# Query copies on ScalarE and a fused last normalisation on VectorE in a two-layer kernel

## The chip, the core and the metric

The kernel runs on one core of a Trainium2 chip. The metric is device microseconds (us) of one execution, from a few runs of the same program. TensorE multiplies matrices into PSUM, VectorE and ScalarE do elementwise work and read PSUM, GpSimd does elementwise work on SBUF alone, and SyncE issues the transfers. Each engine works through its own list of instructions in order and waits on semaphores that the others raise.

## What is computed

The input x is (2, 2048, 256) in float32. Two layers follow each other, each with a modulated normalisation ahead of it and a gated residual behind it; the parts that matter here, cut from the reference:

```python
h = _layernorm(x) * (1 + ca) + sa
x = x + ga * attn(h)          # q, k, v, gated state of 16 x 16 per head, then an MLP
h = _layernorm(x) * (1 + cb) + sb
x = x + gb * ffn(h)           # sigmoid encoder, router, 8 experts, sigmoid decoder

# attn: per head and time step
state = state * dt + gt * (kt outer vt)
yt = qt . state
y = y @ Wproj.T
y + square(relu(rms_norm(y) @ Wfc.T)) @ Wcp.T

# the end of ffn
rates = sigmoid(moe_out @ c2s_w + c2s_b)
dec = sigmoid(rates @ dec_w + dec_b)
(dec - mean) * rsqrt(var + 1e-05) * ln_g + ln_b
```

The recurrence is done in chunks of 32 time steps, as products of small matrices.

## The kernel before

The 4096 rows are eight blocks of 512, taken in turn from the two batches. For each block the first layer is a chain of parts whose names begin with G, the rest (the MLP of the first layer and the second layer) a chain whose names begin with F, X, Y and Z. The program is nine steps: step n emits the G parts of block n and the other parts of block n-1, so seven steps hold both. Four lists written out by hand, `ORDER_PE`, `ORDER_ACT`, `ORDER_DVE` and `ORDER_POOL` (lines 307 to 330), say in which order each engine emits the parts; `steps` (line 335) walks through them. What an engine does for a part stands in its `emit`. Waits count semaphores: `done(table, n, name)` is the count at which the named sub-step of block n is finished.

The parts that matter, in a step's order:

- F1a to F3a: the MLP. TensorE makes `fc` (8 groups) and `cp`, ScalarE the relu and its square (lines 832, 836), VectorE the square again and the difference (lines 1078, 1083), since every float32 operand is split in a rounded part and a rest.
- G0 to G2: normalisation of block n, transposes (G1), then q, the hidden layer of the gate, and k, v (G2a, G2b). ScalarE copies q from PSUM to `qs` (line 764). The PSUM banks of q are written again by kv2 and kv3 of G2b.
- F4: transposes of the second normalisation; ScalarE lines 840, 843, VectorE line 1119.
- G3: gates and kT. ScalarE makes `df`, `gt`, `dt` and copies kT (lines 770 to 777). VectorE runs two scans (line 1039). GpSimd makes `Qx`, the two masked copies of `qs` (line 1247), then `BA` (line 1254) and `Vx` (line 1257).
- F5a, F5b: the encoder, two of four columns each: TensorE `enc`, ScalarE a sigmoid and a copy (lines 851, 855), VectorE the rest (line 1123).
- G5: ScalarE spreads the scans' ends to `px` (line 782); VectorE multiplies `qs` by the scans (line 1045). `px` is read much later, by VectorE's scan of line 1065.
- G6a, G6b: TensorE line 523, VectorE four scans (line 1052). F6: the router's input, TensorE line 443 again, ScalarE line 858. F7 to F9: the router (VectorE lines 1130 to 1166). GQ: the chunk scores, from `Qx` and `kT` (TensorE line 537).
- X, Y, Z with the number of an expert: spread of its weight and first layer (X), relu and rest (Y), second layer (Z). Between them GU, GI, GJ are the state update, the inner part and the state's part of block n on TensorE (lines 562, 577, 596); ScalarE line 793 takes GU from PSUM, VectorE line 1065 scans the state.
- F20, F21: the decoder's two layers (ScalarE 899, 901 and 905, VectorE 1127). G11, G13, G14: output projection of block n and its copies (ScalarE 810, 815, 820, VectorE 986).
- The end of F21b: VectorE takes the statistics of `dec` (lines 1195, 1200), GpSimd makes `rstd2` and then, for all blocks but the last, normalises in three passes, (dec - mean) * rstd, times `gscale`, plus `x1` (lines 1290, 1294, 1297), and SyncE stores. For the last block VectorE does these passes (lines 1205, 1211, 1214).

Of the kernel before, what the change touches and what calls it, by code (L numbers as in the profile page):

```python
# [66 lines left out]
G_ACT = ["hT0", "xh0", "hT1", "xh1", "m1s", "q0", "q1", "df0", "df1", "gt", "dt", "kT0", "kT1", "pend", "U", "Sm", "carry", "yT0", "yT1", "y2a", "y2b", "sq"]  # L67
G_DVE = ["stats", "mv", "xn", "xl0", "xl1", "kv0", "kv1", "kv2", "kv3", "P0", "P1", "qP",
         "D0", "D1", "D2", "D3", "A0", "A1", "A2", "A3", "S", "yl0", "yl1"]
G_POOL = ["var", "rstd", "dz", "Qx", "B0", "B1", "B2", "B3", "V0", "V1", "V2", "V3", "Ks0", "Ks1", "Ks2", "Ks3"]  # L70
# [15 lines left out]
    + ["mTl"] + [f"ral{m}" for m in range(4)] + ["stats3", "mv3"]  # L86
F_POOL = ["var", "rstd", "x1b", "var3", "rstd3", "dn", "g3", "out"]
# [7 lines left out]
def build(nc, x, w_d, c_d, s_d, v_d, a_d, e_d, n_d, p_d, out):  # L95
# [3 lines left out]
    with ctx:  # L99
# [320 lines left out]
        def _(pe):  # L420
# [46 lines left out]
            def emit(part, n, b):  # L467
# [442 lines left out]
        def _(dve):  # L910
# [70 lines left out]
            def emit(part, n, b):  # L981
# [210 lines left out]
                if part == "F21b":  # L1192
# [9 lines left out]
                    if last_block(n):  # L1202
                        dve.wait_ge(f_pool, done(F_POOL, n, "rstd3"))
                        for i in range(NT):
                            last = V.tensor_scalar(dec[:, i, :], dec[:, i, :], mv2[:, i, 0:1], rstd2[:, i:i + 1],
                                                   ALU.subtract, ALU.mult)
                        last.then_inc(end_dve, 1)
                        dve.wait_ge(end_dve, 1)
                        for a in range(2):
                            t_ = slice(2 * a, 2 * a + 2)  # L1210
                            V.tensor_tensor(dec[:, t_, :], dec[:, t_, :], gscale[b][:, :].unsqueeze(1).to_broadcast([P, 2, C]),
                                            ALU.mult).then_inc(end_dve, 1)
                            dve.wait_ge(end_dve, 2 * a + 2)
                            V.tensor_tensor(res[:, t_, :], dec[:, t_, :], x1[:, t_, :], ALU.add).then_inc(end_dve, 1)
# [4 lines left out]
        def _(pool):  # L1219
# [15 lines left out]
            def emit(part, n, b):  # L1235
# [45 lines left out]
                if part == "F21b":  # L1281
# [3 lines left out]
                    if last_block(n):  # L1285
                        return
                    pool.wait_ge(f_pool, done(F_POOL, n, "rstd3"))
                    carry_wait(nc.gpsimd)
# [79 lines left out]
```

## Time and profile before

| | |
|---|---|
| runs shown, us | 985.3, 985.63, 994.73 (median 985.63) |
| the profiled execution, us | 991.33, span 989.5 |
| mean granted TensorE clock | 0.931 of full speed |
| busy: TensorE, VectorE, ScalarE, GpSimd | 86%, 69%, 49%, 28% of the span |

A profile is one execution, taken by the hardware profiler. A row of a timeline is one instruction, or several of one kind in a row, with its start in us from the span's start, its duration and, in brackets, the idle time of its engine before it and what ended that. The granted clock is TensorE's, in parts of 2.4 GHz; 0.50 is 1.2 GHz. Matmuls are pipelined, so their durations overlap.

### The profile page before, as it was taken

The numbers are of one execution on the slowest core, as the hardware profiler recorded it, in microseconds if no ns is written. First come the engines' busy times: TensorE is split into PE (matmuls) and PEld (weight loads), VectorE is DVE, ScalarE is ACT, GpSimd is POOL, SyncE is SP. The second block draws the span as 40 slices with busy tenths as digits, with TensorE's granted clock in tenths as the row PEclk, the third lists the DMA queues.
The fourth block names the chain that finished last, engine by engine and source line by source line (L and its number), as shares of the span: only waits on it lengthen the run. The fifth ranks groups of instructions, "written<-read, shape, count | busy, mean of one in ns | idle before, by whom it ended". The sixth has DMA issues, their size and how long they took to land.

```text
span 989.5 us, 31052 instructions
## 1 busy us (share of the span) xinstructions
PE 849.1 (86%) x13840; PEld 655.1 (66%) x13888; DVE 686.5 (69%) x1206; ACT 484.6 (49%) x910; POOL 278.3 (28%) x278
## 2 busy tenths in 40 slices
PE   3964897999889997999889998999888997996594
PEld 3654774688567974688567975688566974685343
DVE  3565677858776679758785778758775778746383
ACT  1320444664645554663654554663554554662452
POOL 2410044024700643034700652034600653023000
PEclk9975899999989999999998997999989998998788
DMA  6022000001000000001000000001000000000000
GB/s 272 1 72 87 1 22 2 5 2 43 1 4 4 22 22 3 5 2 43 2 4 3 23 22 3 4 2 43 1 4 4 22 1 3 4 2 22 0 1 22
DMA packets 11477, 19.81 MB, mean 20 GB/s; under 512 B 848, under 2 KB 9296, under 8 KB 11216
## 3 DMA queue, kind: packets, MB, share of 16 engines
q1 hardware_dynamic: 11344, 17.83, 5.3%
q8 instruction: 108, 1.77, 0.8%
q14 instruction: 25, 0.20, 0.1%
HBM read 13.63 MB, written 4.19 MB: 18 GB/s over the span
## 4 chain that ended last, share of the span: by engine, by line
PE 64%; ACT 14%; DVE 13%; issue 8%; DMA 1%; POOL 0%; SPq 0%; POOLq 0%; ACTq 0%; DVEq 0%
PE pf L443 9%; PE pf L444 8%; PE pf L445 8%; PE pf L685 3%; PE pg L443 3%; PE pg L577 3%; PE pg L444 3%; PE pg L445 3%; PE pf L701 3%; PE pf L686 3%; DVE R L1123 2%; PE pf L702 2%; PE pg L596 2%; PE pg L562 2%; DVE Ux L1039 2%
## 5 line engine op out<-in xcount | busy, mean ns | idle before, releaser
L359 POOL TENSOR_TENSOR idle<-K 128x1 f32<-128x1 f32 x39 | 13.0, 333 | 648.7 <-DVE mv L1200 451.3
L443 PE MATMUL pf<-W_hi,R 128*128 128x256 f32 x384 | 110.1, 287 | 2.1 <-DVE R L1127 1.9
L1182 DVE SCALAR_TENSOR_TENSOR xn<-pf,W,h2T 128x512 f32<-128x512 f32 x128 | 90.5, 745 | 29.6 <-ACT h2T L883 22.9
L890 ACT ACTIVATE R<-xn 128x512 fp32r<-128x512 f32 x128 | 80.0, 630 | 59.9 <-DVE xn L1182 52.0
L444 PE MATMUL pf<-W_lo,R 128*128 128x256 f32 x384 | 107.7, 281 | 0.0
L445 PE MATMUL pf<-W_hi,R 128*128 128x256 f32 x384 | 107.6, 280 | 0.0
L1190 DVE SCALAR_TENSOR_TENSOR R<-xn,R 128x512 fp32r<-128x512 f32 x128 | 85.5, 689 | 7.6 <-ACT R L890 3.0
L443 PEld LDWEIGHTS pf<-W_hi,R 128*128 128x128 f32 x384 | 72.3, 188 | 8.1 <-DVE R L1127 4.0
L832 ACT ACTIVATE h2T<-pf 128x512 f32<-128x512 f32 x64 | 38.3, 598 | 78.0 <-PE pf L445 76.4
L443 PE MATMUL pf<-R,W_hi 128*128 128x512 f32 (+1 forms) x128 | 56.3, 440 | 22.1 <-DVE R L1123 16.9
L444 PEld LDWEIGHTS pf<-W_lo,R 128*128 128x128 f32 x384 | 72.2, 188 | 1.8
L445 PEld LDWEIGHTS pf<-W_hi,R 128*128 128x128 f32 x384 | 72.6, 189 | 0.0
L1078 DVE TENSOR_TENSOR kT<-h2T 128x512 f32<-128x512 f32 x64 | 50.1, 783 | 22.9 <-ACT h2T L832 22.9
L1083 DVE TENSOR_TENSOR R<-kT,R 128x512 fp32r<-128x512 f32 x64 | 63.9, 998 | 2.6 <-PE pf L445 0.4
L577 PE MATMUL pg<-BA,Vx 32*32 32x32 f32 x4096 | 44.8, 206 | 18.5 <-issue 9.9
L685 PE MATMUL pf<-R,W 128*128 128x512 f32 x128 | 56.4, 441 | 2.4 <-DVE R L1190 2.2
L443 PE MATMUL pf<-YH,WF 128*128 128x512 f32 x128 | 52.2, 408 | 4.3 <-issue 4.3
L444 PE MATMUL pf<-R,W_hi 128*128 128x512 f32 (+1 forms) x128 | 53.7, 419 | 1.8 <-issue 1.8
L445 PE MATMUL pf<-R,W_lo 128*128 128x512 f32 (+1 forms) x128 | 53.9, 421 | 1.1 <-issue 1.1
L1123 DVE TENSOR_TENSOR R<-xn,R 128x512 fp32r<-128x512 f32 x32 | 32.3, 1043 | 32.4 <-ACT R L855 32.4
L701 PE MATMUL pf<-R,E 128*128 128x512 f32 x128 | 54.6, 426 | 0.0
L702 PE MATMUL pf<-R,E 128*128 128x512 f32 x128 | 53.7, 419 | 0.0
(206 smaller groups left out, 2185.6 us busy)
## 6 DMA issues: line engine op xcount, KB each, us to landing
xin<-x SPq DMA_DIRECT2D x8, 512.0 KB, 3.7
out<-x SPq DMA_DIRECT2D x7, 512.0 KB, 3.0
Qx<-s SPq DMA_DIRECT2D x1, 1024.0 KB, 7.1
h2T<-v SPq DMA_DIRECT2D x2, 512.0 KB, 7.9
x<-v SPq DMA_DIRECT2D x2, 512.0 KB, 8.5
BA<-a SPq DMA_DIRECT2D x1, 832.0 KB, 8.7
K<-c SPq DMA_DIRECT2D x1, 687.0 KB, 5.2
Sx<-p SPq DMA_DIRECT2D x1, 512.0 KB, 8.9
```

Source lines behind the costliest of these rows:

```text
L443: mm(out_, a, b, start=start, stop=False, skip_group_check=True)
L444: mm(out_, a, b_lo, start=False, stop=False, skip_group_check=True)
L445: return mm(out_, a_lo, b, start=False, stop=stop, skip_group_check=True)
L577: last = mm(pg[c][d_, (NT * h + i) * CH:(NT * h + i + 1) * CH], Vx[s_, i, 4 * h + j, 2 * a:2 * a + 2, :].rearrange("p a d -> p (a d)"), BA ...
L685: mm(pf[3][:, :], we2[:, m, e, :], Rr(q % 3), start=(q == 0), stop=False, skip_group_check=True)
L701: mm(pf[1 + m][:, :], we1[:, e, cols], c1, start=True, stop=False, skip_group_check=True)
L702: mm(pf[1 + m][:, :], we1[:, e, cols], c2, start=False, stop=True, skip_group_check=True).then_inc(f_pe, 1)
L890: A(Rr(q % 3), whole[:, q % 2, :], ACT.Relu).then_inc(f_act, 1)
L1083: V.tensor_tensor(Rr(4 + m % 4), square[:, m % 2, :], R[:, m % 4, :], ALU.subtract).then_inc(f_dve, 1)
L1123: V.tensor_tensor(Rr(4 + m), whole[:, m % 2, :], R[:, m, :], ALU.subtract).then_inc(f_dve, 1)
L1182: V.scalar_tensor_tensor(whole[:, q % 2, :], pf[1 + q % 2][:, :], w("eb1")[:, q:q + 1], spc[:, e % 2, :], ALU.add, ALU.mult).then_inc(f_dv ...
L1190: V.scalar_tensor_tensor(Rr(3 + q % 2), whole[:, q % 2, :], 0.0, R[:, q % 3, :], ALU.max, ALU.subtract).then_inc(f_dve, 1)
```

## The change

It does three things.

1. ScalarE makes the masked query copies `Qx` from q's PSUM banks, two behind each `qs` copy, in G2a; GpSimd's four operations on `qs` are gone. kv2 and kv3 wait for `Qx0` and `Qx1` instead of q0 and q1; VectorE's G5 waits for q1.
2. The last normalisation is two fused VectorE passes of four operations, in all blocks: (dec - mean) * gscale, then times rstd plus `x1`. GpSimd keeps the making of `rstd2`. SyncE's store waits for VectorE. In the last block each half of the output is stored behind two of the second pass's operations.
3. All four lists are new.

The diff without the lists:

```diff
-G_ACT = [..., "m1s", "q0", "q1", "df0", ...]
+G_ACT = [..., "m1s", "q0", "Qx0", "q1", "Qx1", "df0", ...]
-    + ["mTl"] + [f"ral{m}" for m in range(4)] + ["stats3", "mv3"]
-F_POOL = ["var", "rstd", "x1b", "var3", "rstd3", "dn", "g3", "out"]
+    + ["mTl"] + [f"ral{m}" for m in range(4)] + ["stats3", "mv3", "dg", "out"]
+F_POOL = ["var", "rstd", "x1b", "var3", "rstd3"]
...
             def store(n, t, b):
-                sp.wait_ge(f_pool, done(F_POOL, n, "out"))
+                sp.wait_ge(f_dve, done(F_DVE, n, "out"))
...
                 if part == "G2b":
-                    for i, bank, freed in ((0, 1, None), (1, 2, "m1s"), (2, 3, "q0"), (3, 0, "q1")):
+                    for i, bank, freed in ((0, 1, None), (1, 2, "m1s"), (2, 3, "Qx0"), (3, 0, "Qx1")):
...
                     if part == "GQ0":
-                        pe.wait_ge(g_pool, done(G_POOL, n, "Qx"))
+                        pe.wait_ge(g_act, done(G_ACT, n, "Qx1"))
...
                         A(qs[:, h, :], pg[bank][:, :], ACT.Copy).then_inc(g_act, 1)
+                        for a in range(2):
+                            last = A(Qx[:, h, a, :], pg[bank][:, :], ACT.Copy, scale=k("pair")[:, a:a + 1])
+                        last.then_inc(g_act, 1)
...
                 if part == "G5":
-                    dve.wait_ge(g_pool, done(G_POOL, n, "Qx"))
+                    dve.wait_ge(g_act, done(G_ACT, n, "q1"))
...
-                    if last_block(n):
-                        dve.wait_ge(f_pool, done(F_POOL, n, "rstd3"))
-                        for i in range(NT):
-                            last = V.tensor_scalar(dec[:, i, :], dec[:, i, :], mv2[:, i, 0:1], rstd2[:, i:i + 1],
-                                                   ALU.subtract, ALU.mult)
...
+                    mine(F_DVE, n, "mv3")
+                    carry_wait(nc.vector)
+                    for i in range(NT):
+                        last = V.scalar_tensor_tensor(dec[:, i, :], dec[:, i, :], mv2[:, i, 0:1], gscale[b][:, :], ALU.subtract, ALU.mult)
+                    last.then_inc(f_dve, 1)
+                    dve.wait_ge(f_pool, done(F_POOL, n, "rstd3"))
+                    mine(F_DVE, n, "dg")
+                    carry_wait(nc.vector)
+                    for i in range(NT):
+                        last = V.scalar_tensor_tensor(res[:, i, :], dec[:, i, :], rstd2[:, i:i + 1], x1[:, i, :], ALU.mult, ALU.add)
+                        if last_block(n) and i % 2:
+                            last.then_inc(end_dve, 1)
+                    if not last_block(n):
+                        last.then_inc(f_dve, 1)
...
                 if part == "G3":
-                    pool.wait_ge(g_act, done(G_ACT, n, "q1"))
-                    carry_wait(nc.gpsimd)
-                    for h in range(2):
-                        for a in range(2):
-                            last = G.tensor_scalar(Qx[:, h, a, :], qs[:, h, :], k("pair")[:, a:a + 1], 0.0, ALU.mult, ALU.add)
-                    last.then_inc(g_pool, 1)
...
-                    for i in range(NT):
-                        last = G.tensor_scalar(dec[:, i, :], dec[:, i, :], mv2[:, i, 0:1], rstd2[:, i:i + 1],
-                                               ALU.subtract, ALU.mult)
-                    last.then_inc(f_pool, 1)
-                    pool.wait_ge(f_pool, done(F_POOL, n, "dn"))
-                    G.tensor_tensor(dec[:, :, :], dec[:, :, :], gscale[b][:, :].unsqueeze(1).to_broadcast([P, NT, C]),
-                                    ALU.mult).then_inc(f_pool, 1)
-                    pool.wait_ge(f_pool, done(F_POOL, n, "g3"))
-                    G.tensor_tensor(res[:, :, :], dec[:, :, :], x1[:, :, :], ALU.add).then_inc(f_pool, 1)
```

What the new lists move, at three places. Line numbers of the changed kernel are 3 higher between ScalarE's G2a and VectorE's F21b.

ScalarE between kT and the router's input, before:

```order
L777 ACTIVATE kT<-pg 128x512 x2
L782 ACTIVATE px<-Ux 128x32x16 x2
L851 ACTIVATE xn<-pf,W 128x512
L855 ACTIVATE R<-xn 128x512
...
L858 ACTIVATE cont<-pf,W 64x512
```

and now (the pair of rows 854 and 858 stands four times):

```order
L780 ACTIVATE kT<-pg 128x512 x2
L854 ACTIVATE xn<-pf,W 128x512
L858 ACTIVATE R<-xn 128x512
...
L785 ACTIVATE px<-Ux 128x32x16 x2
L861 ACTIVATE cont<-pf,W 64x512
```

The px copies of G5 have moved from ahead of F5a to behind F5b.

TensorE behind the last expert group (X8, which ends with line 707), before:

```order
L707 MATMUL pf<-R,W_lo 64x512
L596 MATMUL pg<-qs,Sm 32x32 x64
L443 MATMUL pf<-R,W_hi 128x512
...
L443 MATMUL pg<-WP,YH 128x256
...
L443 MATMUL pf<-W_hi,R 128x256
...
L724 MATMUL pf<-W_hi 128x256
```

and now:

```order
L707 MATMUL pf<-R,W_lo 64x512
L354 LDWEIGHTS K
L596 MATMUL pg<-qs,Sm 32x32 x32
L443 MATMUL pf<-R,W_hi 128x512
...
L596 MATMUL pg<-qs,Sm 32x32 x32
...
L596 MATMUL pg<-qs,Sm 32x32 x64
L443 MATMUL pf<-W_hi,R 128x256
...
L724 MATMUL pf<-W_hi 128x256
L443 MATMUL pg<-WP,YH 128x256
```

The first two GJ groups have come behind X8, the pairs of F20 (`R,W_hi`) stand between GJ groups, and the projection G13 (`WP,YH`) has moved behind F21 (`W_hi,R` and line 724), so that it is the last part of the step.

VectorE at the same place, now:

```order
L1177 TENSOR_TENSOR R<-pf,R 128x512
L1130 TENSOR_TENSOR R<-xn,R 128x512 x4
L989 TENSOR_TENSOR y2T<-pg,YH 128x8x64 x2
L1198 BN_STATS stat<-xn 128x6 x4
...
L1203 BN_AGGR mv<-stat 128x2 x4
...
L1208 SCALAR_TENSOR_TENSOR xn<-xn,mv,gscale 128x256 x4
...
L1214 SCALAR_TENSOR_TENSOR x<-xn,rstd,x 128x256 x4
L1081 TENSOR_TENSOR kT<-h2T 128x512
```

Before, the y2T rows stood ahead of the four subtractions of F20, and nothing stood between the statistics and the first product of F1.

## Rows read from the trace of the kernel before

**Rows 1.** Waits of TensorE, 677 to 792: total us, times, longest us.

```profile
PE pf L443 <- DVE R L1123: 2.4, 2, 2.2
...
PE pg L577 <- ACT Ux L793: 0.8, 1, 0.8
```

**Rows 2.** Chain of waits, 676 to 725: start us, us, engine, tile, line.

```profile
694.98 2.77 DVE Ux L1039 x2
...
698.89 1.18 ACT px L782
...
706.99 0.69 PE pf L443
```

**Rows 3.** VectorE's timeline, same step.

```profile
701.34 2.51 DVE L1123 TENSOR_TENSOR R<-xn,R 128x512 fp32r<-128x512 f32 x2 [3.60 <-ACT R L855]
703.78 2.13 DVE L1045 TENSOR_TENSOR qs<-qs,Ux 128x512 f32<-128x512 f32 x2
705.84 1.70 DVE L1123 TENSOR_TENSOR R<-xn,R 128x512 fp32r<-128x512 f32 x2
```

**Rows 4.** ScalarE's timeline, same step.

```profile
691.16 0.78 ACT L840 ACTIVATE h2T<-pf,modT 128x512 f32<-128x512 f32 x1 [5.46 <-PE pf L424]
...
695.00 1.11 ACT L777 ACTIVATE kT<-pg 128x512 f32<-128x512 f32 x2
697.84 2.23 ACT L782 ACTIVATE px<-Ux 128x512 f32<-128x512 f32 x2 [1.73 <-DVE Ux L1039]
699.94 0.70 ACT L851 ACTIVATE xn<-pf,W 128x512 f32<-128x512 f32 x1
...
709.85 0.68 ACT L858 ACTIVATE cont<-pf,W 64x512 f32<-64x512 f32 x1 [4.34 <-PE pf L445]
```

**Rows 5.** TensorE's timeline, same step.

```profile
689.13 0.39 PE L443 MATMUL pg<-A_hi,R 128*128 128x512 f32 x1
...
695.11 0.50 PE L443 MATMUL pf<-R,W_hi 128*128 128x512 f32 x1
...
700.82 1.88 PE L523 MATMUL pg<-BA,K 128*128 128x512 f32 x4
```

**Rows 6.** Windows: length, busy us (count) of PE, PEld, DVE, ACT, POOL, clock, DMA.

```profile
361.60:379.10 17.50, 15.00 (x65) 9.61 (x65) 13.08 (x15) 12.06 (x20) 15.26 (x14) 1.00 0.00 0
...
390.30:420.70 30.40, 28.61 (x977) 20.54 (x982) 24.32 (x34) 18.61 (x38) 0.00 (x0) 1.00 0.02 5
420.70:436.60 15.90, 15.08 (x223) 13.89 (x224) 6.64 (x16) 10.51 (x25) 0.00 (x0) 1.00 0.01 2
691.20:709.90 18.70, 16.22 (x65) 10.26 (x65) 14.20 (x15) 12.07 (x21) 15.87 (x16) 0.92 0.00 1
529.50:549.50 20.00, 17.69 (x224) 16.00 (x223) 6.72 (x16) 10.75 (x26) 0.00 (x0) 0.83 0.01 2
```

**Rows 7.** Groups by line: count, busy us, mean ns, idle before, releaser.

```profile
L596 PE MATMUL pg<-qs,Sm 32*32 32x32 f32 x2048 | 24.6, 199 | 11.5 <-issue 10.9 <-PE pg L577 0.2
...
L1127 DVE TENSOR_TENSOR R<-xn,R 128x512 fp32r<-128x512 f32 x32 | 22.1, 692 | 21.7 <-ACT R L901 21.7
...
L753 ACT ACTIVATE kv<-pg,modT 128x512 f32<-128x512 f32 x16 | 12.3, 770 | 16.1 <-PE pg L424 16.1
...
L764 ACT ACTIVATE qs<-pg 128x512 f32<-128x512 f32 x16 | 9.6, 598 | 12.2 <-PE pg L445 12.2
```

**Rows 8.** GpSimd's and VectorE's timelines, same step.

```profile
668.70 2.72 POOL L1297 TENSOR_TENSOR x<-xn,x 128x1024 f32<-128x1024 f32 x1
...
669.20 2.77 DVE L1083 TENSOR_TENSOR R<-kT,R 128x512 fp32r<-128x512 f32 x1
...
702.24 4.15 POOL L1257 TENSOR_TENSOR Vx<-kv,gt 128x256 f32<-128x256 f32 x4
```

**Rows 9.** VectorE's timeline at the end.

```profile
982.90 1.38 DVE L1205 TENSOR_SCALAR xn<-xn,mv,rstd 128x256 f32<-128x256 f32 x4 [1.63 <-POOL rstd L1233]
...
986.37 0.69 DVE L1214 TENSOR_TENSOR x<-xn,x 128x512 f32<-128x512 f32 x1
```

More of the change, by code:

```diff
@@ L66 @@
         "y2a", "y2b"]
-G_ACT = ["hT0", "xh0", "hT1", "xh1", "m1s", "q0", "q1", "df0", "df1", "gt", "dt", "kT0", "kT1", "pend", "U", "Sm", "carry", "yT0", "yT1", "y2a", "y2b", "sq"]
+G_ACT = ["hT0", "xh0", "hT1", "xh1", "m1s", "q0", "Qx0", "q1", "Qx1", "df0", "df1", "gt", "dt", "kT0", "kT1", "pend", "U", "Sm", "carry", "yT0", "yT1", "y2a", "y2b", "sq"]
 G_DVE = ["stats", "mv", "xn", "xl0", "xl1", "kv0", "kv1", "kv2", "kv3", "P0", "P1", "qP",
          "D0", "D1", "D2", "D3", "A0", "A1", "A2", "A3", "S", "yl0", "yl1"]
-G_POOL = ["var", "rstd", "dz", "Qx", "B0", "B1", "B2", "B3", "V0", "V1", "V2", "V3", "Ks0", "Ks1", "Ks2", "Ks3"]
+G_POOL = ["var", "rstd", "dz", "B0", "B1", "B2", "B3", "V0", "V1", "V2", "V3", "Ks0", "Ks1", "Ks2", "Ks3"]
 F_PE = ["fc0", "fc1"] + [s for m in range(6) for s in (f"fc{m + 2}", f"cp{m}")] + ["cp6", "cp7", "hT0", "hT1"] \
@@ L303, in build @@
         silu_bc = xn2[:, 2:4, :].rearrange("p a c -> p (a c)").rearrange("p (k b m) -> p k b m", k=2, b=2)
-        ORDER_PE = ["F1a", "G0a", "G0b", "F1b", "F2a", "F2b", "G1", "F3a", "F3b", "G2a", "G2b", "F4", "G3", "F5a",
[5 rows of a table removed]
-        ORDER_ACT = ["F1a", "G0a", "F1b", "F2a", "F2b", "F3a", "F3b", "G0b", "G1", "G2a", "G2b", "F4", "G3", "G5",
[5 rows of a table removed]
-        ORDER_DVE = ["F1a", "F1b", "G0a", "F2a", "G0b", "F2b", "G1", "G2a", "F3a", "F3b", "G2b", "F4", "G3", "F5a",
[5 rows of a table removed]
-        ORDER_POOL = ["F1a", "G0a", "F1b", "F2a", "G0b", "G1", "F2b", "F3a", "G2a", "F3b", "F4", "G2b", "F5a", "G3",
[5 rows of a table removed]
+        ORDER_PE = ["G0a", "F1a", "F1b", "F2a", "G0b", "F2b", "G1", "F3a", "G2a", "G2b", "F3b", "F4", "G3", "F5a",
[5 rows of a table added]
+        ORDER_ACT = ["G0a", "F1a", "G0b", "F1b", "F2a", "F2b", "G1", "F3a", "F3b", "G2a", "G2b", "F4", "G3", "F5a",
[5 rows of a table added]
+        ORDER_DVE = ["F1a", "F1b", "G0a", "F2a", "G0b", "F2b", "F3a", "G1", "G2a", "F3b", "G2b", "F4", "G3", "F5a",
[5 rows of a table added]
+        ORDER_POOL = ["F1a", "G0a", "F1b", "F2a", "G0b", "G1", "G2a", "F2b", "F3a", "G2b", "F3b", "F4", "F5a", "F5b",
[5 rows of a table added]
         PAIRS = {"F1a": (0, 1), "F1b": (2, 3), "F2a": (4, 5), "F2b": (6, 7), "F5a": (0, 1), "F5b": (2, 3),
@@ L414, in _ @@
             for a in range(2):
-                sp.wait_ge(end_dve, 2 * a + 3)
+                sp.wait_ge(end_dve, a + 1)
                 sp.dma_start(ov[1, SEQ // BLK - 1, :, 2 * a:2 * a + 2, :], res[:, 2 * a:2 * a + 2, :]).then_inc(stored, 16)
@@ L1201, in emit @@
                     last.then_inc(f_dve, 1)
-                    if last_block(n):
-                        dve.wait_ge(f_pool, done(F_POOL, n, "rstd3"))
-                        for i in range(NT):
-                            last = V.tensor_scalar(dec[:, i, :], dec[:, i, :], mv2[:, i, 0:1], rstd2[:, i:i + 1],
-                                                   ALU.subtract, ALU.mult)
-                        last.then_inc(end_dve, 1)
-                        dve.wait_ge(end_dve, 1)
-                        for a in range(2):
[L1210 to L1214, printed above, removed]
+                    mine(F_DVE, n, "mv3")
[12 more added lines that the diff above has]
+                        last.then_inc(f_dve, 1)
             steps(ORDER_DVE, emit)
@@ L1242, in emit @@
                 if part == "G3":
-                    pool.wait_ge(g_act, done(G_ACT, n, "q1"))
-                    carry_wait(nc.gpsimd)
-                    for h in range(2):
-                        for a in range(2):
-                            last = G.tensor_scalar(Qx[:, h, a, :], qs[:, h, :], k("pair")[:, a:a + 1], 0.0, ALU.mult, ALU.add)
-                    last.then_inc(g_pool, 1)
                     full = [P, HEADS, CH]
@@ L1284, in emit @@
                     rsqrt(mv2, rstd2, LN_EPS, F_POOL, f_pool, n, "var3")
[L1285 to L1288, printed above, removed]
-                    for i in range(NT):
-                        last = G.tensor_scalar(dec[:, i, :], dec[:, i, :], mv2[:, i, 0:1], rstd2[:, i:i + 1],
-                                               ALU.subtract, ALU.mult)
-                    last.then_inc(f_pool, 1)
-                    pool.wait_ge(f_pool, done(F_POOL, n, "dn"))
-                    G.tensor_tensor(dec[:, :, :], dec[:, :, :], gscale[b][:, :].unsqueeze(1).to_broadcast([P, NT, C]),
-                                    ALU.mult).then_inc(f_pool, 1)
-                    pool.wait_ge(f_pool, done(F_POOL, n, "g3"))
-                    G.tensor_tensor(res[:, :, :], dec[:, :, :], x1[:, :, :], ALU.add).then_inc(f_pool, 1)
             steps(ORDER_POOL, emit)
```

40 rows, old and new, of tables (ORDER_ACT, ORDER_DVE, ORDER_PE, ORDER_POOL) are left out of this document.

## The prediction

> **What bounds the kernel now.** I read the waits of TensorE first: in the sixth of the seven steps in which one block's G parts run beside the previous block's F parts, its largest wait on another engine is at line 443 for VectorE's line 1123, 2.4 us in two pieces, the longer 2.2 [rows 1]; the other six show the same 2.4. Next the chain of waits in that step [rows 2]: VectorE's two scans of line 1039 (694.98, 2.77 us), ScalarE's px copy of line 782, and later TensorE's matmul at 706.99; what lies between is on VectorE [rows 3]: line 1123, the product of line 1045, line 1123 again, one behind the other from 701.34. The reader should see why px stands in a chain that does not use its data. ScalarE's rows [rows 4] show kT done at 695.00 + 1.11 = 696.11, then a wait for the scans, px from 697.84 for 2.23, and only behind it, at 699.94, the sigmoid of line 851 whose result line 1123 needs. TensorE had begun the group that feeds this sigmoid at 695.11 [rows 5]. Last the stretches: in a step at full clock (granted 1.00) TensorE is busy 28.61 of 30.40 us in the expert phase and 15.08 of 15.90 around the step's end, against 15.00 of 17.50 from F4 to F6 [rows 6]. So a microsecond off that chain is a microsecond off the step, and one off GpSimd alone is nothing.
>
> **The px copy goes behind F5b.** ScalarE's list now has F5a, F5b, G5. The six matmuls from 695.11 end at about 696.7 (24 of them, 695.11 to 700.82, are 0.238 each [rows 5]). ScalarE is free at 696.11, so its sigmoid starts at 696.8, and VectorE 1.40 later, as from 699.94 to 701.34 now: 698.2, 3.1 us sooner. From there VectorE works as it does now, 2.51, 2.13 and 1.70 without a gap [rows 3], and is done 6.2 later, at 704.4. TensorE is through G6a at 700.82 + 1.88 = 702.7 [rows 5] and wants the third and fourth subtraction at 704.15 and 704.85; neither is late by over 0.1. F6 ends twelve matmuls after 702.7, at 705.7, and ScalarE's line 858, which now starts at 709.85, starts at 705.75. That is 4.1 us, but this step ran F6 partly at half clock (granted 0.92 over the stretch, 18.70 us); at full clock the stretch is 17.50 [rows 6] and becomes 14.55. I count 2.95 us, and 7 x 2.95 = 20.7. What follows (the four scans of line 1052, the router's F7 and F8) starts from the same two events and moves with them; px, then at about 702.9 to 705.1, is done before line 858 asks for ScalarE, and its reader, the scan of line 1065, is in the expert phase.
>
> **Qx on ScalarE.** Four copies from PSUM with a scale. Such a form is not in the trace; below it lies the plain copy, 598 ns, above it the 128x512 operation with scale and bias, 770 ns [rows 7]. I take 0.68, between them. Two follow each q copy. ScalarE is idle for 5.46 us before 691.16, so the second q copy ends at 685.70 now [rows 4] and the last Qx would end at about 685.7 + 4 x 0.6 = 688.1 to 685.7 + 4 x 0.8 = 688.9: hidden. The PSUM bank they hold is wanted by the matmul at 689.13 [rows 5], still later. Cost 0; without this cover it would be 2.7 us per step. On GpSimd the Qx operations stood ahead of BA (line 1254), which now starts when dt is there; TensorE wanted BA at 700.82 and had it, so this gives nothing by itself. VectorE's product of line 1045 waited for Qx too and was later than it anyway: nothing.
>
> **The last normalisation on VectorE.** Two passes of four 128x256 operations. Four of a similar kind in a row take 1.38 [rows 9], and the same number of elements as two-tensor operations of line 1127 takes 2 x 0.69 [rows 7]; with gaps I take 1.5 per pass. The first runs while GpSimd makes rstd (a wait of 1.63), so the end of the program, where VectorE now takes from 982.90 to 986.37 + 0.69 = 987.06 [rows 9], ends near 984.5: 2.5 us sooner. In the seven other blocks the passes stand between the statistics and line 1078 of the next step, 3.2 us in VectorE's way. The new TensorE list puts G13 (24 matmuls of 256 columns, 24 x 0.12 = 2.9 us at half of the 0.238 above) behind F21b, and G14 stands behind F21b on ScalarE; by my count VectorE is done 4.8 us after F21b's end and the first relu arrives 5.9 after it. So the passes are hidden, and the relu is late by some 0.8, of which 0.3 reaches TensorE. If G13 did not cover them, they would cost up to 3.2.
>
> **GpSimd leaves VectorE alone in F1.** Now the last addition on GpSimd (668.70, 2.72) holds a VectorE subtraction that starts at 669.20 for 2.77 us [rows 8], against 0.69 for this operation elsewhere [rows 7]. TensorE has no wait of size in that stretch, so I count nothing for its removal.
>
> **The moved lists.** In the expert phase GJ0 and GJ1 go out behind X8. All 2048 records of line 596 took 24.6 us with 11.5 idle before them [rows 7]; two of the 32 groups are 1.5 to 2.3. They come back in the next stretch, around F20a, so this sums to zero. New there: GJ0 alone (0.8) covers ScalarE's copy and VectorE's subtraction of the experts' result (0.60 + 0.69), a hole of some 0.6; and G13 no longer stands between F20b and F21a, which leaves up to 0.9 until the fourth subtraction of F20. In the expert phase VectorE's scan of line 1065 moves ahead of a subtraction that TensorE waits for, up to 1.5, in place of the wait for line 793 that exists today, 0.8 [rows 1]. Bounds per step: 0, if the holes fall into issue gaps that exist now; 1.9 with all of them. I take 0.8 with the late relu in it, nearer the lower end, since line 596 alone has 11.5 us of such gaps. 7 x 0.8 = +5.6.
>
> **Sum.** -20.7 + 5.6 - 2.5 = -17.6. The profiled execution took 991.33 us (span 989.5 and 1.8 around it) and would become 973.7. The median shown, 985.63, is 5.7 below it, which is of the size of the half-clock stretches: the F4-to-F6 stretch alone differs by 1.2 us between two steps [rows 6]. Against the median: **968 us**.
>
> **A rule against it.** VectorE's line 1123 took 1.25 each beside GpSimd's BA and its line 1045 1.07 beside Vx, instead of 0.69 [rows 3, 7]: stretched, not stopped; the 2.77 at 669.20 ended only with GpSimd's operation [rows 8]. After the change the first four of them run beside Vx, four operations in 4.15 [rows 8]. The Trainium skill, "SBUF — State Buffer", section "SBUF: two separate sides", says that the port pair VectorE and GpSimd share is a lock held for a whole instruction, in which a VectorE operation with two SBUF inputs takes part against a GpSimd operation that reads SBUF. By that rule each of the four would end a whole GpSimd operation later; the trace agrees at 669.20 and not at 701.34.
>
> **Rivals.**
> 1. *The forecast*, 968: 0.57. Its own range is 957 (half-clock stretches in F5 to F9 shrink too, the lists cost 0) to 976 (the lists cost 1.9 per step).
> 2. *VectorE is stopped beside Vx.* Four operations of 1.04 + 0.69 = 1.73 in place of 1.25, 1.25, 1.07 and 1.07 are 2.3 us per step, 16 in all: 984. For it speaks 669.20, against it the four operations beside BA and Vx themselves. 0.12.
> 3. *Slower.* The holes ahead of F20a and in F21a let the clock fall. Around the step's end it is at 2.4 GHz in the step of 15.90 us; in the stretch from 529.5 it had 0.83 on average, part of it at 1.2, and took 20.00 for the same work [rows 6]. If all seven steps do that, 7 x 4.1 = 28.7, less 6 for the ones that do now, and the lists cost their full 1.9 (+7.7): 968 + 23 + 7 = 998. It makes the change slower from 2.5 us per step on top of the forecast's 0.8. 0.11.
> 4. *The chain was not px.* If line 1123 then waits for something else, only the end and the lists remain: 985.6 + 5.6 - 2.5 = 989. Against it: the scans end at 697.75, before the 698.2 above. 0.08.
> 5. *More than the chain*: TensorE no longer pauses ahead of F6's second half, the clock holds through F9, and the expert phase gains from its new order: 950 to 957. 0.12.
>
> **Numbers.** 1% (9.9 us) is about what a measurement of this kernel can tell from no change. Faster by more, below 975.8: 0.53 of 1, all of 5, 0.05 of 2: 0.70. Within 1%: the rest of 1, 0.07 of 2, 0.02 of 3, 0.07 of 4: 0.20. Slower by more: 0.09 of 3 and the worst of 4: 0.10. The range of 8 in 10 goes from 953 (half of 5 left out) to 985 (2 inside, 3 and 4 out).
>
> **What would show it.** In the changed trace TensorE's wait at line 443 for line 1126 (line 1123 before) should fall from 2.4 us per step to under 0.5, px should stand behind four pairs of ScalarE operations, and the stretch from F4's first ScalarE operation to line 861 (858 before) should be 14 to 15 us. Ahead of F1 VectorE should show eight fused operations and TensorE no wait for line 1086 above 0.5. The forecast is wrong if that stretch stays at 17, if TensorE waits over 1 us at F20a and F21a in each step, or if the clock is at 1.2 GHz behind these.

## The result, and the profile after

The changed kernel takes **973.87 us** (median of 4 runs, 972.34 to 974.08) against 986.08 for the kernel before beside it: a ratio of 0.984, 95% interval 0.9802 to 0.9879. Timed once more on another occasion it took 973.12 (970.69 to 976.22) against 989.44, ratio 0.9813 (0.9756 to 0.987). It is faster by some 12 to 16 us. The profiled execution took 972.34 us, its span and its busy times are in the page's first part:

```profile
span 970.6 us, 31075 instructions
...
PE 842.5 (87%) x13840; PEld 651.2 (67%) x13888; DVE 690.6 (71%) x1278; ACT 500.6 (52%) x942; POOL 169.5 (17%) x189
```

TensorE's waits in the sixth common step (from 667.6 to 774; the columns are those of [rows 1]):

```profile
PE pg L537 <- issue: 1.9, 1, 1.9
PE pf L685 <- DVE R L1193: 1.5, 1, 1.5
...
PE pf L443 <- DVE R L1177: 0.7, 1, 0.7
...
PE pf L443 <- DVE R L1126: 0.4, 1, 0.4
```

The 2.4 us for line 1123 of [rows 1] are 0.4 for the same instruction, now line 1126. The 0.8 for ScalarE's line 793 have become 1.5 for VectorE's line 1193, and at F20a there are 0.7 for line 1177 that were not there. VectorE in that step, which answers to [rows 3]:

```profile
685.01 3.21 DVE L1042 TENSOR_TENSOR_SCAN Ux<-D,K 128x528 f32<-128x528 f32 x2
688.39 1.23 DVE L1126 TENSOR_TENSOR R<-xn,R 128x512 fp32r<-128x512 f32 x1 [0.17 <-ACT R L858]
689.79 1.29 DVE L1126 TENSOR_TENSOR R<-xn,R 128x512 fp32r<-128x512 f32 x1 [0.17 <-ACT R L858]
691.00 2.56 DVE L1048 TENSOR_TENSOR qs<-qs,Ux 128x512 f32<-128x512 f32 x2
693.48 2.14 DVE L1126 TENSOR_TENSOR R<-xn,R 128x512 fp32r<-128x512 f32 x2
```

The idle 3.60 us ahead of line 1123 are gone, though the operations are about as long as before or longer. ScalarE, which answers to [rows 4]:

```profile
674.65 1.26 ACT L766 ACTIVATE Qx<-pg,K 128x512 f32<-128x512 f32 x2
...
676.26 1.29 ACT L766 ACTIVATE Qx<-pg,K 128x512 f32<-128x512 f32 x2
681.60 0.78 ACT L843 ACTIVATE h2T<-pf,modT 128x512 f32<-128x512 f32 x1 [4.05 <-PE pf L424]
...
687.00 0.69 ACT L854 ACTIVATE xn<-pf,W 128x512 f32<-128x512 f32 x1 [0.45 <-PE pf L445]
...
693.04 2.21 ACT L785 ACTIVATE px<-Ux 128x512 f32<-128x512 f32 x2
696.62 0.68 ACT L861 ACTIVATE cont<-pf,W 64x512 f32<-64x512 f32 x1 [1.37 <-PE pf L445]
```

Four Qx copies cost 1.26 + 1.29 us, and ScalarE still idles 4.05 ahead of F4. From line 843 to line 861 it is 15.02 us; before, from line 840 to 858, it was 18.69, and 17.50 in a step that ran at 2.4 GHz throughout [rows 6]. To see where the time went I cut each of the seven common steps in three: from F4's first ScalarE row to the router's copy of the logits on VectorE; from the first spread to the experts' result on ScalarE; from there to the next step's first relu. The sums over seven steps, in this order, before (columns as [rows 6]; the first two rows are the first stretch of steps 2 and 3):

```profile
249.60:273.40 23.80, 20.51 (x102) 12.11 (x112) 17.36 (x19) 15.41 (x25) 18.20 (x18) 0.93 0.00 1
361.60:383.70 22.10, 18.82 (x103) 11.41 (x112) 17.09 (x19) 15.38 (x25) 18.19 (x18) 1.00 0.00 0
...
sum 161.00, PE 138.09 PEld 82.54 DVE 120.49 ACT 107.75 POOL 127.42; mean PE 19.73 PEld 11.79 DVE 17.21 ACT 15.39 POOL 18.20
...
sum 215.70, PE 203.66 PEld 146.72 DVE 170.25 ACT 131.69 POOL 0.00; mean PE 29.09 PEld 20.96 DVE 24.32 ACT 18.81 POOL 0.00
...
sum 119.10, PE 109.66 PEld 100.78 DVE 46.83 ACT 74.17 POOL 0.01; mean PE 15.67 PEld 14.40 DVE 6.69 ACT 10.60 POOL 0.00
```

And after:

```profile
247.70:267.20 19.50, 18.26 (x78) 11.36 (x79) 17.93 (x18) 15.48 (x25) 14.63 (x13) 1.00 0.00 1
...
sum 136.80, PE 128.18 PEld 79.82 DVE 125.22 ACT 108.39 POOL 103.06; mean PE 18.31 PEld 11.40 DVE 17.89 ACT 15.48 POOL 14.72
...
sum 209.50, PE 196.61 PEld 141.45 DVE 170.41 ACT 128.79 POOL 0.00; mean PE 28.09 PEld 20.21 DVE 24.34 ACT 18.40 POOL 0.00
...
sum 131.30, PE 123.33 PEld 109.47 DVE 70.94 ACT 75.69 POOL 11.71; mean PE 17.62 PEld 15.64 DVE 10.13 ACT 10.81 POOL 1.67
```

The first stretch gave 24.2 us: about 2.5 per step where both ran at 2.4 GHz (22.1 to 19.5), and 4.2 in the four steps in which it had run at 0.93 on average, which after the change none does. The expert phase gave 6.2, and the end of the step took 12.2 back. The way from the first relu to ScalarE's first row of G1 lost 0.4 per step (19.0 to 18.6), in six steps. These make -24.2 - 6.2 + 12.2 - 2.4 = -20.6 against the -18.9 us between the two spans; what is left lies in the start (+1.2) and in rounding. The end of the program, which answers to [rows 9]:

```profile
964.96 1.26 DVE L1208 SCALAR_TENSOR_TENSOR xn<-xn,mv,gscale 128x256 f32<-128x256 f32 x3
...
966.76 1.27 DVE L1214 SCALAR_TENSOR_TENSOR x<-xn,rstd,x 128x256 f32<-128x256 f32 x3
```

From the last statistics to the last instruction of VectorE it is 3.5 us instead of 5.8. The last step as a whole, from its first relu to the end, is only 0.3 us shorter (105.9 instead of 106.1): the rest of it became longer by 2.

### The profile page after: what moved, and what is told of

Read it like the earlier page. It is cut to its first block, busy times and chain, and to the rows that moved or that the text cites. A ratio compares the mean times of both kernels' runs of the same rounds, so it can differ in the third digit from the quotient of the medians.

```text
span 970.6 us, 31075 instructions
## 1 busy us (share of the span) xinstructions
PE 842.5 (87%) x13840; PEld 651.2 (67%) x13888; DVE 690.6 (71%) x1278; ACT 500.6 (52%) x942; POOL 169.5 (17%) x189
## 4 chain that ended last, share of the span: by engine, by line
PE 67%; ACT 13%; DVE 10%; issue 8%; DMA 1%; POOL 0%; SPq 0%; DVEq 0%; ACTq 0%
PE pf L443 9%; PE pf L444 8%; PE pf L445 8%; PE pf L685 4%; PE pg L443 3%; PE pg L577 3%; PE pg L444 3%; PE pg L445 3%; PE pf L701 3%; PE pf L702 3%; PE pf L686 3%; PE pf L678 3%; PE pg L562 2%; DVE qs L1048 2%; DVE R L1126 2%
## 5 line engine op out<-in xcount | busy, mean ns | idle before, releaser
L359 POOL TENSOR_TENSOR idle<-K 128x1 f32<-128x1 f32 x24 | 7.4, 306 | 722.8 <-DVE mv L1203 430.9
L1081 DVE TENSOR_TENSOR kT<-h2T 128x512 f32<-128x512 f32 x64 | 44.0, 688 | 45.3 <-ACT h2T L835 45.1
L443 PE MATMUL pf<-R,W_hi 128*128 128x512 f32 (+1 forms) x128 | 57.6, 450 | 11.3 <-DVE R L1177 5.0
L685 PE MATMUL pf<-R,W 128*128 128x512 f32 x128 | 57.0, 446 | 11.5 <-DVE R L1193 10.6
L1252 POOL TENSOR_TENSOR BA<-K,dt 128x512 f32<-128x512 f32 x32 | 50.1, 1595 | 40.6 <-ACT dt L777 40.6
L701 PE MATMUL pf<-R,E 128*128 128x512 f32 x128 | 56.4, 441 | 0.0
L702 PE MATMUL pf<-R,E 128*128 128x512 f32 x128 | 55.5, 434 | 0.0
L577 PEld LDWEIGHTS pg<-BA,Vx 32*32 32x32 f32 x4096 | 39.1, 108 | 22.1 <-issue 21.5
L686 PE MATMUL pf<-R,W 128*64 128x512 f32 x128 | 52.0, 406 | 1.2 <-issue 1.2
L445 PE MATMUL pf<-R,W_lo 128*128 128x512 f32 (+1 forms) x128 | 51.6, 403 | 0.0
```

Source lines behind the costliest of these rows:

```text
L443: mm(out_, a, b, start=start, stop=False, skip_group_check=True)
L445: return mm(out_, a_lo, b, start=False, stop=stop, skip_group_check=True)
L577: last = mm(pg[c][d_, (NT * h + i) * CH:(NT * h + i + 1) * CH], Vx[s_, i, 4 * h + j, 2 * a:2 * a + 2, :].rearrange("p a d -> p (a d)"), BA ...
L685: mm(pf[3][:, :], we2[:, m, e, :], Rr(q % 3), start=(q == 0), stop=False, skip_group_check=True)
L686: mm(pf[3][0:MOE, :], we2[:, m, e, 0:MOE], Rr(3 + q % 2), start=False, stop=False, skip_group_check=True).then_inc(f_pe, 1)
L701: mm(pf[1 + m][:, :], we1[:, e, cols], c1, start=True, stop=False, skip_group_check=True)
```

## The experiments

My theory from the result was that of the prediction: px in front of F5a held up VectorE's line 1123, moving it gave the time, Qx gave nothing, and the lists took some back. Its main rival: something else in that stretch, GpSimd above all, held VectorE up.

**px alone**, in the kernel before:

```diff
-"G3", "G5", "F5a", "F5b", "G6a",   # ORDER_ACT
+"G3", "F5a", "F5b", "G5", "G6a",
```

> The kernel before, with one entry of ScalarE's list moved: G5 (the px copy) behind F5b. Theory (the px copy stood in the chain): the stretch from F4's first ScalarE operation to the router's input falls from 17.5 to 15.0 us at full clock, as in the changed kernel, and TensorE's wait for line 1123 from 2.4 to about 0.4 us per step; 7 x 2.5 = 17.5, so 986 becomes about 968.5, less if the lists behind do not keep it. Rival (Qx on GpSimd or VectorE's other work also bounds this stretch): line 1123 keeps waiting, 980 to 986.

977.02 us against 990.65, ratio 0.9844 (0.979 to 0.9899). F4 to the router input is 15.6 to 16.1, so px was in the chain, but it did not bring the whole: TensorE still waits 6.1 us in 8 waits at line 443 for line 1123.

**px back**, in the changed kernel (the reverse edit):

> The changed kernel, with G5 put back ahead of F5a in ScalarE's list and nothing else. Theory: the 2.4 us wait per step comes back, 973.9 + 17.5 = 991, which is slower than the kernel before, since the new lists by themselves cost something. Rival (the gain comes from Qx and the lists): 974 to 978.

981.82, ratio 0.9897 (0.9842 to 0.9951). Without px's move the change keeps about half of its gain or more (8.8 us of 12 to 16). In the changed kernel the move is worth 8, not 20.7, and the same wait is 9.6 us (8 waits) instead of 2.5. Neither expectation held: the truth lies between.

**The fused passes alone**, with the lists of before (the three GpSimd passes become the two of the change):

> The kernel before, with the last normalisation as two fused VectorE passes and its own lists kept, so that the projection G13 still stands ahead of F21. Theory (the passes are hidden only by G13 behind F21): VectorE starts F1's first product 3.2 us later, the first cp group waits about 2.2 us, 7 x 2.2 = 15, less 2.3 at the end: 986 becomes about 999. Rival (F1 has room, or GpSimd's absence gives it back): 984.

1011.35, ratio 1.0175 (1.0106 to 1.0244): slower, by more than expected. VectorE in the sixth step:

```profile
679.06 1.27 DVE L1211 SCALAR_TENSOR_TENSOR x<-xn,rstd,x 128x256 f32<-128x256 f32 x3
680.25 0.69 DVE L1078 TENSOR_TENSOR kT<-h2T 128x512 f32<-128x512 f32 x1
680.97 0.69 DVE L1083 TENSOR_TENSOR R<-kT,R 128x512 fp32r<-128x512 f32 x1
```

Line 1078 starts without a gap behind the last pass: its relu had been there. From the first relu to G1 it is 21.4 to 22.9 us in place of 19.0, on average +3.6, and six times that are 22 us, the whole loss. TensorE's wait for line 1083 is 2.3 us per step (16.4 in 7 waits), near the 2.2 expected, and the one step that stayed at a granted clock of 1.00 up to F4 lost 2.4; in the other five the clock was 0.95 and the loss 3.8 to 4.0. So the cover, G13 behind F21b, is needed.

**Qx alone**, in the kernel before:

```diff
 A(qs[:, h, :], pg[bank][:, :], ACT.Copy).then_inc(g_act, 1)
+for a in range(2):
+    last = A(Qx[:, h, a, :], pg[bank][:, :], ACT.Copy, scale=k("pair")[:, a:a + 1])
+last.then_inc(g_act, 1)
```

> The kernel before, with Qx made by ScalarE from PSUM and its own lists kept (px still ahead of F5a). Theory: hidden on ScalarE and of no use to the chain, 986 within 3 us. Rival (GpSimd's Qx held up VectorE's scans, BA or the product of line 1045 in the chain): 975 to 980. Rival (the banks of q come free too late): 995 or more.

975.96, ratio 0.9841 (0.9786 to 0.9895). My theory fell: Qx gives by itself as much as px, and the rival's reason shows in the rows of VectorE, with px still ahead of F5a:

```profile
692.71 0.99 DVE L1126 TENSOR_TENSOR R<-xn,R 128x512 fp32r<-128x512 f32 x1 [3.58 <-ACT R L858]
693.95 0.78 DVE L1126 TENSOR_TENSOR R<-xn,R 128x512 fp32r<-128x512 f32 x1 [0.25 <-ACT R L858]
694.65 1.71 DVE L1048 TENSOR_TENSOR qs<-qs,Ux 128x512 f32<-128x512 f32 x2
696.29 1.28 DVE L1126 TENSOR_TENSOR R<-xn,R 128x512 fp32r<-128x512 f32 x2
```

and in those of GpSimd:

```profile
686.56 5.44 POOL L1251 TENSOR_TENSOR BA<-K,dt 128x512 f32<-128x512 f32 x4 [2.70 <-ACT dt L777]
691.96 3.26 POOL L1254 TENSOR_TENSOR Vx<-kv,gt 128x256 f32<-128x256 f32 x4
```

The idle 3.58 is there as before; but BA now starts behind dt, and GpSimd is done at 695.2, so the six operations take 4.76 us where [rows 3] have 6.34. The new theory: Qx on GpSimd delayed BA and Vx into the time in which VectorE works for F5 and G5, and there the two engines hold each other up.

**Qx twice** tests this: the kernel of the last experiment, but GpSimd makes four operations of the size of its Qx copies at their old place, from a constant table into a tile that nobody reads; nothing waits for their result.

```diff
+pool.wait_ge(g_act, done(G_ACT, n, "q1"))
+...
+    G.tensor_scalar(Qdummy[:, :], A_hi[:, h * BLK:(h + 1) * BLK], k("pair")[:, a:a + 1], 0.0, ALU.mult, ALU.add)
```

> The kernel before with Qx copied by ScalarE, and GpSimd made to do four operations of the same size at the place where its Qx copies stood (they read a constant table and write a tile that nobody reads; nothing waits for them but GpSimd itself). Theory: what Qx alone gave (976 instead of some 988) came from GpSimd being done earlier with BA and Vx, which stretch VectorE's operations; with the four operations back it is lost, the stretch from F4 to the router input is 17.3 to 18.5 us again, and the time is 984 to 992. Rival: it came from VectorE's product no longer waiting for Qx; then the stretch stays at 16.1 and the time at 974 to 978.

991.92 us (10 runs) against 991.69, ratio 0.999 (0.9953 to 1.0027): all of it is lost, though nothing waits for the result of the four operations. F4 to the router input is 18.0 to 18.8 again. VectorE and GpSimd:

```profile
697.92 3.26 DVE L1043 TENSOR_TENSOR_SCAN Ux<-D,K 128x528 f32<-128x528 f32 x2
...
704.78 2.52 DVE L1127 TENSOR_TENSOR R<-xn,R 128x512 fp32r<-128x512 f32 x2 [3.60 <-ACT R L859]
707.22 2.13 DVE L1049 TENSOR_TENSOR qs<-qs,Ux 128x512 f32<-128x512 f32 x2
709.27 1.71 DVE L1127 TENSOR_TENSOR R<-xn,R 128x512 fp32r<-128x512 f32 x2
```

```profile
695.98 5.69 POOL L1253 TENSOR_SCALAR Qdummy<-A_hi,K 128x512 f32<-128x512 f32 x4
701.65 4.07 POOL L1259 TENSOR_TENSOR BA<-K,dt 128x512 f32<-128x512 f32 x4
705.68 4.15 POOL L1262 TENSOR_TENSOR Vx<-kv,gt 128x256 f32<-128x256 f32 x4
```

The durations of the six operations are those of [rows 3] to 0.01 us, so it is GpSimd's work beside them that makes them long; the pair of scans ahead of them, now beside the four new operations, is 0.5 longer than before. That BA and Vx are also late as data is not the reason: in the whole trace TensorE's weight loads wait 2.7 us for GpSimd's results, against the 16 us lost. How one engine holds up the other is in the last section.

**px and Qx together**, otherwise the kernel before:

> The kernel before with the px copy behind F5b and the Qx copies on ScalarE; the last normalisation stays on GpSimd and the other lists stay. Theory: both edits shorten one and the same wait (VectorE's chain from the sigmoid of F5 to F6), so they do not add: the stretch from F4's first ScalarE operation to the router input is 15.0 to 15.3 us as in the change, and the time is 970 to 976. Rival: the two act at different places and add (977 and 976 alone, each some 10 to 14 below before): 963 to 966.

965.15 against 991.69, ratio 0.9698 (0.9655 to 0.9741), better than the change. The stretch is 15.0 in all seven steps, as my theory had it, and yet the time is that of the rival. To the logits' copy the stretch is shorter than before by 2.7 per step with px, 2.3 with Qx and 3.4 with both, so there the two do not add; but the times nearly do, 13.6 and 14.7 against 26.5. The difference sits in the other stretches, whose granted clock differs from execution to execution (the px kernel's expert phase took 31.4 per step, this one's 31.0); with one profile of each I cannot split it further. Of the 12 us between the px kernel and this one, the stretch up to the logits' copy holds 5; the cause of the other 7 is not shown.

**The normalisation back on GpSimd**, in the changed kernel:

> The change with the last normalisation put back on GpSimd, lists as changed. Theory: under these lists the fused passes are covered by G13 and bring only the shorter end of the program (2.3 us): 975 to 978, the stretch from the last statistics to F1 as in the change. Rival 1: taking GpSimd off VectorE's port ahead of F1 was worth something in each step: 980 to 985. Rival 2: the passes still cost VectorE time in each step (0.7 us or more): 968 to 972.

978.16, ratio 0.9844 (0.9792 to 0.9896), just above what was expected and some 4 to 5 above the change. The end is 2.3 longer; from relu to G1 it is 18.9 instead of 18.6, a little from GpSimd's absence. And the difference to the last kernel is the new lists alone: 13.0 us. They cost more than the fused passes bring.

**The state scan later**, in the changed kernel:

```diff
-"X2", "GU3", "GI0", "Z1", "Y2", "GI1", "X3", "Z2",   # ORDER_DVE
+"X2", "GI0", "Z1", "Y2", "GI1", "X3", "GU3", "Z2",
-"GI3", "GS", "GI4", "Y3", "GI5", "GI6", "X4", "Z3",   # ORDER_ACT
+"GI3", "GI4", "Y3", "GI5", "GI6", "X4", "GS", "Z3",
```

> The change with the state scan of line 1068 moved on VectorE from behind X2 to behind X3, and the copy of its result (GS on ScalarE) behind X4. Theory: TensorE's wait of 1.5 us per step at line 685 for line 1193 in the expert phase is this scan's; without it each step is 1.2 to 1.5 shorter, 963 to 967. Rival: another wait takes its place at once (the next expert's product, or the copy of the mask spread), since VectorE is busy 2.7 of each 3.3 us there: 971 to 976.

968.47 against 973.87 and 973.12, ratio to before 0.9725 (0.9674 to 0.9777). Between the two: the wait at line 685 falls from 10.6 to 5.9 us in all, and the time by as much. So some 5 us of the lists' cost are this scan ahead of Y2.

**The new end of the step alone**: the change with its lists only from X7 on.

> The change with its lists only from X7 on (GJ0 to GJ3 around F20, G13 and G14 behind F21b); up to there the lists are those of before, with px behind F5b. Theory: the new lists cost in two places, the scan ahead of Y2 in the expert phase (5.4 us, which this kernel doesn't have) and the new end of the step, where ScalarE's first relu comes 9.7 us after dec instead of 6.0 (it has this): 967 to 971. Rival 1: the end of the step costs nothing, all the cost lay in the expert phase: 961 to 964. Rival 2: the fused passes are not covered with the old start of the step: above 974.

978.69, ratio 0.9877 (0.9832 to 0.9922): slower than the theory and the first rival had it. The second rival's time came true but not its reason: from relu to G1 it is 18.6 us, as in the change, so the passes are covered. It is also 5.6 us slower than the change itself beside it (973.12): the part of the new lists ahead of X7, which this kernel lacks, gives some time back to the new end, in spite of the scan ahead of Y2.

**The fused passes for the last block alone**, with px, Qx and the lists of before:

> The kernel before with px behind F5b, Qx on ScalarE, and the fused normalisation for the last block alone; the seven other blocks are normalised on GpSimd, and all other lists stay as before. Theory: the end of the program is 2.3 us shorter, as between before and the change (5.8 to 3.5 us from the last statistics on), and nothing else moves: 961.5 to 963.5 against the 965.15 of the two edits without it. Rival: the end is set by GpSimd's rstd, or the clock takes it back: 964.5 to 966.

**962.93 us** (961.16 to 963.56) against 989.44, ratio 0.9709 (0.9666 to 0.9752), as the theory had it, and the fastest kernel here: 10 us below the change (970.69 to 976.22 in the same comparison). These two kernels have the same first stretch (136.8 and 136.9 in sum). The expert phase and the end of the step in the first of them, the new end (seven steps, columns as above):

```profile
sum 214.50, PE 198.53 PEld 138.96 DVE 167.94 ACT 132.15 POOL 0.00; mean PE 28.36 PEld 19.85 DVE 23.99 ACT 18.88 POOL 0.00
...
sum 131.10, PE 122.75 PEld 109.30 DVE 70.84 ACT 75.80 POOL 11.73; mean PE 17.54 PEld 15.61 DVE 10.12 ACT 10.83 POOL 1.68
```

and in the second, the old end:

```profile
sum 214.80, PE 205.05 PEld 146.93 DVE 168.74 ACT 131.89 POOL 0.00; mean PE 29.29 PEld 20.99 DVE 24.11 ACT 18.84 POOL 0.00
...
sum 114.90, PE 106.86 PEld 98.45 DVE 46.34 ACT 73.95 POOL 0.00; mean PE 15.27 PEld 14.06 DVE 6.62 ACT 10.56 POOL 0.00
```

The new end, with GJ0 and GJ1 behind X8, is 16.2 us longer and takes 6.5 us of TensorE's work out of the expert phase, which gets 0.3 us shorter. There TensorE's waits for line 1193, over the whole span, are in the new end's kernel

```profile
PE pf L685 <- DVE R L1193: 10.5, 14, 1.3
```

and in the old end's

```profile
PE pf L685 <- DVE R L1193: 3.2, 6, 1.3
```

What GJ0 and GJ1 filled is now waited for. The end itself has the two fused passes (eight operations) and the moved G13 in it as well; I did not move GJ0 and GJ1 apart from these, so their share of the 16.2 us is argued and not shown.

**GI0 and GI1 behind Z2** on TensorE, an attempt to better the last kernel:

```diff
-"X3", "GI0", "GI1", "Z2", "Y3", "X4",   # ORDER_PE
+"X3", "Z2", "GI0", "GI1", "Y3", "X4",
```

> The kernel with px, Qx and the fused end (lists otherwise as before), with GI0 and GI1 on TensorE behind Z2 instead of ahead of it. Theory: TensorE's wait of 0.8 us per step at line 577 for ScalarE's copy of U (line 796) goes, since Z2's operands are there already: 956 to 959. Rival: VectorE's scan behind X3 makes Y3 late, and TensorE, with GI0 and GI1 already spent, waits for it by as much: 961 to 965.

966.52 (962.0 to 968.49), ratio 0.9742 (0.9691 to 0.9792): the waits of 7.7 us for ScalarE's copy of U are down to one of 2.1 and the time is not better. It is above the rival's range too, and the rival's reason is not there: the waits for line 1193 are 2.9 us against 3.2. In place of the waits that went, TensorE has longer gaps without a releaser at line 577 (14.8 us in 12 against 9.0 in 6), so that in all it stands as long at that line as before (16.9 against 16.7). Why, I leave open.

**The change once more**, beside the three kernels above:

> The change itself, unaltered, beside the other kernels of this job. If its gain is a property of the kernel and not of the chip it was timed on: 971 to 976 with before at 985 to 992. Rival: its distance to before differs from chip to chip by as much as 5 us: 966 to 970, or 977 to 980.

973.12, as said at the start.

## Why the prediction was right, and where its steps were not

- **The time** came out within the range, 5.9 above the 968 (973.87) and in the direction given. Against the profiled execution the sum gave 973.7, and the profiled execution after took 972.34. The level failed: I took the sum off 985.63, a median of three runs, as if the half-clock stretches of the profiled execution were not usual. Before has been 986.08 to 991.69 in the medians since, so its profiled 991.33 was no outlier.
- **"I count 2.95 us, and 7 x 2.95 = 20.7"**, for px. The stretch gave 24.2. The steps inside came as predicted: the first sigmoid 5.4 us after F4's first row (5.6 predicted), VectorE's line 1126 at 6.8 (7.0), line 861 at 15.0 (14.6). But 20.7 for px alone is wrong: it is worth 13.6 us alone and 8 in the changed kernel. At 2.4 GHz the way to line 858 (861 now) is shorter by 2.5 per step with both edits and by 1.4 to 1.9 with px alone, not by 2.95.
- **"So this gives nothing by itself"**, for Qx: this is the step that failed. I followed only the data, from Qx to BA to TensorE, which had BA in time. But BA and Vx hold up VectorE's operations that run beside them; they ran beside F5 and G5 because Qx stood ahead of them. Alone it is worth 14.7 us, next to the moved px some 12 (977.02 to 965.15). In the changed kernel F5 comes earlier and BA and Vx run beside these six operations again (7.2 us in sum, 6.34 before), so there this reason is shown for a part of the 12 at most. The rows were there: [rows 3] against the 0.69 of [rows 7], and I used them only for what speaks against the change.
- **Qx costs ScalarE nothing**: right. Two take 1.26 to 1.29 us in a row, 0.63 to 0.65 for each instead of the 0.68 taken, and an idle 4.05 us stands behind them.
- **"7 x 0.8 = +5.6"** for the lists. The parts it sums are -6.2 in the expert phase and +12.2 at the end of the step, +6.0 together against the kernel before. But this was not the lists' own cost, and the statement failed that GJ0 and GJ1 "come back in the next stretch, so this sums to zero": taken out of the expert phase they leave waits for VectorE behind. With the old lists the two edits are at 965.15, 13.0 below the kernel with the new lists and GpSimd's normalisation: the lists cost 13.0, close to the 1.9 per step that the prediction gave as their upper bound. TensorE waits some 0.7 at F20a (line 1177) and 0.5 at F21a (line 1130) in most steps: each is under the 1 us named as a sign against the forecast, the two together are over it.
- **The sum is right in part by luck.** px and Qx together are worth 26.5 us where 20.7 and 0 were forecast, the lists cost 13.0 where 5.6 was, and the fused passes bring 4 to 5 where 2.5 was: two errors of 6 and 7 us with opposite signs.
- **"So the passes are hidden"**: right with G13 behind F21b (18.6 from relu to G1), and 3.6 per step without it (3.2 given as the bound).
- **The end, -2.5**: -2.3 from the last statistics on, though the last step as a whole gained 0.3. **GpSimd's absence in F1, 0**: 0.3 per step.
- **The rivals.** I read [rows 3] wrongly as "stretched, not stopped": 1.25 and 1.07 are means of two operations. One by one, line 1123 at 701.34 ends 0.55 us after the BA operation that ran when it began, just as the row at 669.20 ends 0.55 after GpSimd's (668.70 + 2.72 = 671.42 and 669.20 + 2.77 = 671.97). By the Trainium skill, "SBUF — State Buffer", section "SBUF: two separate sides", one of the two engines fully blocks for a whole instruction; the rows of both places agree with it (the numbers are in the last section). So VectorE is stopped beside Vx, and what failed of that rival is its price. An operation waits only for the rest of the one that is running, and in a row the engines take turns, at 1.07 per VectorE operation beside Vx and not 1.73. That cost was in [rows 3] already, so 16 us on top did not come. The slower case needed a fallen clock at the step's end; that stretch is granted 1.00 in all seven steps, and before it was 0.83 and 0.90 in two. "The chain was not px" was half true.

## What to carry to other kernels

An operation that nobody waits for can still cost time, by pushing its engine's later work beside that of a neighbour which then has to wait: when VectorE's operations have two lengths in one profile, look at what GpSimd does beside the long ones, and at what stands ahead of that in GpSimd's list. Look at single operations, since the mean of a row of several hides who waited for whom. A bundle of edits is worth taking apart even when it wins: two of its parts alone were some 8 us better than the whole. Work that fills an engine's waits is not free to move, as the waits stay behind.

## What the runs showed of the hardware

Where an operation of VectorE on two float32 tensors in SBUF meets BA or Vx on GpSimd, the two engines do not run side by side: the one that starts second stands until the first has ended. VectorE's 128x512 operation takes 0.69 us alone [rows 7]. Single operations, in the kernel before:

```profile
701.24 1.04 POOL L1254 TENSOR_TENSOR BA<-K,dt 128x512 f32<-128x512 f32 x1
701.34 1.49 DVE L1123 TENSOR_TENSOR R<-xn,R 128x512 fp32r<-128x512 f32 x1 [3.60 <-ACT R L855]
```

in the changed kernel:

```profile
687.07 2.00 POOL L1252 TENSOR_TENSOR BA<-K,dt 128x512 f32<-128x512 f32 x1
688.39 1.23 DVE L1126 TENSOR_TENSOR R<-xn,R 128x512 fp32r<-128x512 f32 x1 [0.17 <-ACT R L858]
```

and in the kernel with Qx alone:

```profile
692.54 0.61 POOL L1254 TENSOR_TENSOR Vx<-kv,gt 128x256 f32<-128x256 f32 x1
692.71 0.99 DVE L1126 TENSOR_TENSOR R<-xn,R 128x512 fp32r<-128x512 f32 x1 [3.58 <-ACT R L858]
```

VectorE's operation takes 1.49, 1.23 or 0.99 us, but each time it ends 0.55 us after GpSimd's (702.83 and 702.28; 689.62 and 689.07; 693.70 and 693.15). In all traces of this case together, the 551 operations of F5's subtraction and G5's product that began beside a running BA or Vx end 0.54 to 0.55 us after it. With px alone, VectorE was first once, by 0.02 us:

```profile
688.53 0.69 DVE L1123 TENSOR_TENSOR R<-xn,R 128x512 fp32r<-128x512 f32 x1 [0.46 <-ACT R L855]
688.55 1.59 POOL L1254 TENSOR_TENSOR BA<-K,dt 128x512 f32<-128x512 f32 x1
```

It took its 0.69, and GpSimd's operation 1.59 instead of 1.04. Not every operation waits: the copies of line 1032, which read PSUM, keep their 0.68 each beside a GpSimd addition of 2.37 us in the kernel before.

In rows of several the turns look like slower work. GpSimd's four BA and four Vx operations in the changed kernel:

```profile
685.64 6.33 POOL L1252 TENSOR_TENSOR BA<-K,dt 128x512 f32<-128x512 f32 x4 [2.70 <-ACT dt L777]
691.94 4.15 POOL L1255 TENSOR_TENSOR Vx<-kv,gt 128x256 f32<-128x256 f32 x4
```

BA takes 6.33 beside the two scans and F5; 4.07 in the kernel with Qx twice, where VectorE idles 3.60 us beside it. Vx takes 3.26 with idle gaps on VectorE, and 4.15 without. A pair of scans of 128x528 takes 3.21 us beside BA against the 2.77 of [rows 2], where it ran beside GpSimd's Qx.
